# A drain of GpSimd at the end of each turn of the routed loop

## What was changed

One instruction is added to GpSimd's program, in the body of its loop and behind the scatter of the fourth tile: `drain`, at which GpSimd goes on only when its earlier instructions are done. It runs 11 times.

```diff
             with pool.Fori(0, turns) as i:
                 for t in range(4, 8):
                     gather(i, t + ahead)
                     scatter(i, t)
+                pool.drain()
             for t in range(4 * turns + 4, SLOT_TILES):
```

## The computation

```python
h = h + _L0_ffn_ref(_layernorm(h, axis=-1), ...)
# in _L0_ffn_ref, h is (3072, 512), E = 8 experts, F = 352
topk_w, topk_i = _group_limited_topk(scores)
wmat = (one_hot(topk_i, N_EXPERTS) * topk_w[..., None]).sum(axis=1)
g = einsum('th,nfh->ntf', h, gate_w)
u = einsum('th,nfh->ntf', h, up_w)
e = einsum('ntf,nhf->nth', silu(g) * u, down_w)
routed = einsum('nth,tn->th', e, wmat)
shared = silu(h @ sh_gate_w.T) * (h @ sh_up_w.T) @ sh_down_w.T
return routed + shared
```

## Baseline

| | |
|---|---|
| median of 3 runs | 853.55 us (846.64 to 859.49) |
| the profiled execution | 850.02 us, its span 848.3 us |
| mean granted clock of TensorE | 0.983 of full speed |
| TensorE matmuls busy | 753.6 us, 89% of the span |
| VectorE busy | 501.2 us, 59% |
| GpSimd busy | 351.0 us, 41% |
| ScalarE busy | 304.9 us, 36% |
| queue of GpSimd's DMAs (software) | 14,240 packets, 30.06 MB |
| chain that ended last | PE 75%, DVE 13%, DMA 3%, ACT 3%, issue 2%, POOL 1% |

### Profiler output for the unedited kernel

The page is one execution under the profiler, slowest core; times in us unless marked ns, Lnnn a source line. Parts: engine busy times, 40 slices in busy tenths (PEclk is TensorE's granted clock), DMA queues, the critical chain, the costliest instruction groups (busy, mean ns, idle before and its releaser), DMA issues.

```text
span 848.3 us, 18999 instructions
## 1 busy us (share of the span) xinstructions
PE 753.6 (89%) x6735; PEld 469.4 (55%) x6736; DVE 501.2 (59%) x929; ACT 304.9 (36%) x578; POOL 351.0 (41%) x366
## 2 busy tenths in 40 slices
PE   0059998888999999999999889999999999999993
PEld 0059996654455555554554435565665665656651
DVE  7998747587883756747952443564444444444442
ACT  6934325244234261534422322432322323223231
POOL 2087644151480130300067643545545545455432
PEclk9999999899999999999999999999999999999997
DMA  5022144045345051986361438888987777796762
GB/s 215 0 76 73 48 148 167 26 100 124 94 109 102 27 165 38 195 189 167 97 137 41 133 107 198 166 149 137 131 142 126 140 136 131 135 137 134 126 100 37
DMA packets 126894, 99.74 MB, mean 118 GB/s; under 512 B 95888, under 2 KB 96016, under 8 KB 126320
## 3 DMA queue, kind: packets, MB, share of 16 engines
q1 hardware_dynamic: 99344, 43.64, 23.9%
q0 software_dynamic: 14240, 30.06, 19.7%
q10 hardware_dynamic: 13248, 25.17, 10.8%
HBM read 48.46 MB, written 28.15 MB: 90 GB/s over the span
## 4 chain that ended last, share of the span: by engine, by line
PE 75%; DVE 13%; DMA 3%; ACT 3%; issue 2%; SPq 2%; POOL 1%; ACTq 0%; DVEq 0%; POOLq 0%
PE PS L2199 12%; PE PS L2201 12%; PE PS L2200 12%; PE PS L648 7%; PE PS L1145 7%; PE PS L1147 7%; PE PS L1146 7%; PE PS L805 3%; PE PS L2222 2%; SPq L1917 2%; DVE work L1510 1%; DVE big L1505 1%; PE PS L1300 1%; DMA big<-x_dram 1%; DVE big L1064 1%
## 5 line engine op out<-in xcount | busy, mean ns | idle before, releaser
L2199 PE MATMUL PS<-big,work 128*128 x493 | 165.0, 335 | 3.3 <-ACT work L2264 2.0
L2201 PE MATMUL PS<-big,work 128*128 x493 | 165.0, 335 | 0.0
L2200 PE MATMUL PS<-big,work 128*128 x493 | 165.0, 335 | 0.0
L2371 POOL DMA_INDIRECT out_dram<-work x55 | 88.1, 1603 | 119.9 <-DVE work L2339 61.0
L2264 ACT ACTIVATE work<-PS 128x768 f16<-128x768 f16 x55 | 44.6, 811 | 165.3 <-PE PS L2222 130.5
L1754 POOL DMA_INDIRECT slots_dram<-work x48 | 48.8, 1016 | 88.3 <-DVE work L2115 65.2
L2313 DVE SCALAR_TENSOR_TENSOR work<-work 128x352 f16<-128x352 f32 x55 | 32.2, 585 | 88.8 <-ACT work L2271 85.5
L2355 POOL DMA_INDIRECT big<-x_dram,work x55 | 55.5, 1009 | 46.6 <-POOL work L2352 43.8
L2199 PEld LDWEIGHTS PS<-big,work 128*128 128x128 f16 x493 | 48.2, 98 | 37.6 <-issue 4.6
L2201 PEld LDWEIGHTS PS<-big,work 128*128 128x128 f16 x493 | 48.2, 98 | 35.9
L2200 PEld LDWEIGHTS PS<-big,work 128*128 128x128 f16 x493 | 48.1, 98 | 33.1
(11 more groups left out here) (288 smaller groups left out, 1630.8 us busy)
## 6 DMA issues: line engine op xcount, KB each, us to landing
big<-in_weights ACTq DMA_DIRECT2D x33, 272.0 KB, 3.6
work<-in_weights ACTq DMA_DIRECT2D x31, 272.0 KB
work<-in_shared ACTq DMA_DIRECT2D x28, 256.0 KB, 3.1
x_dram<-big SPq DMA_DIRECT2D x24, 256.0 KB, 2.5
out_dram<-big SPq DMA_DIRECT2D x24, 256.0 KB, 2.7
big<-in_par SPq DMA_DIRECT2D x1, 1185.0 KB, 10.6
big<-in_c_real SPq DMA_DIRECT2D x1, 1024.0 KB, 5.7
big<-in_c_imag SPq DMA_DIRECT2D x1, 1024.0 KB, 7.7
```

The lines of the kernel that those rows point to most:

```text
L2199: pe.matmul(out, x_high, w_high, start=start, stop=False)
L2200: pe.matmul(out, x_high, w_low, start=False, stop=False)
L2201: return pe.matmul(out, x_low, w_high, start=False, stop=stop)
L2371: pool.indirect_dma_start(out_d, bass.IndirectOffsetOnAxis(ap=S_NUM[u][:, 0:1], axis=0), YO[u], None, compute_op=ALU.add).then_inc(s_add[u ...
```

## On the chip

Change in run time: +0.99%.

| | before | with the drain |
|---|---|---|
| median of 22 runs each | 850.09 us (846.09 to 861.86) | 858.94 us (853.15 to 869.50) |
| ratio, 95% interval | | 1.0099 [1.0074, 1.0124] |
| profiled execution, its span | 850.02, 848.3 us | 869.50, 867.7 us |

The kernel became 1.0% slower.

The account below looks back on a forecast made before the run. TensorE was taken to bound the kernel where the drain acts. Each drain's 1.4 us was to be absorbed, so 11 x 0 = 0 (15 us if nothing were absorbed): 853 us expected, from 845 to 861.

Parts of the forecast that it names:

- TensorE bounds the loop, and GpSimd is off the path: Between 610 and 650 us: TensorE busy 40.00 of 40.00 us, GpSimd 19.82, so GpSimd doesn't set the end while gathers run ahead.
- The drain's own cost: At each drain in GpSimd's loop: at most 0.84 us, beside 0.57 us of lost overlap, about 1.4 us per turn.
- The slack: Ahead of the same tile's scatter GpSimd waits 2.01 us, which takes up the 1.4 us per turn in full.
- Gathers asked for five tiles ahead: In the loop, even a gather 1.4 us late is asked for five tiles ahead, at 5.85 us per tile.
- the last drain leaves the end of the kernel alone: The last drain stands behind tile 47; seven scatters follow in the old order, so the kernel's end has no drain.
- The rival named: Each loop drain holds GpSimd until the scatter lands; 11 x 2.1 = 23 us reach TensorE, 877 us; slower by over 2%: 0.05.
- Its hold: At each loop drain, GpSimd held until the scatter has landed, as much as 10.1 us, from 619.23 to 629.33.
- Its free time: In each turn of GpSimd's loop, four waits, 4 x 2.01 = 8.0 us, would take up most of the hold.

## Looking back

### Why the prediction was wrong

The forecast was no change: 853 us, 845 to 861, 92% within 2%. The median of 858.94 lies in the range, but the kernel is slower by 1.0% [0.74%, 1.24%], which is clear of noise. That the range holds it is luck: it was the spread of single runs around 853.55, the median of three, and 22 runs of the kernel before give 850.09.

**The main cause.** At each drain GpSimd is held until its last scatter has landed, 3.9 to 6.7 us behind the scatter's own record. In nine turns of four tiles from the first drain on its programme takes 23.3 to 25.6 us (for example from the scatter at 614.81 to that at 638.87, 24.1), against 4 x 5.86 = 23.44 of TensorE. From the scatter of tile 7 to that of tile 47 GpSimd took 247.6 us where it had taken 235.6. Gathers come late, transposes behind them, and TensorE, which had been busy without a gap, waits: 7.7 us are lost across the loop and 5.2 behind the last drain, and 5.4 are won back at the very end, where a drain that both kernels have takes 0.80 us instead of 6.08. A kernel that only waits for the landing, with no drain in the loop, was as slow (1.0093 against 1.0099). With all the drains and a shorter programme of GpSimd, TensorE waited 0.3 us in nine turns. Two drains per turn made 895.6 us, 1.0546 of the kernel before: a loss of 48 us where one per turn costs 9, as a budget that is overrun behaves.

**TensorE bounds the loop, and GpSimd is off the path:** right for the kernel before; wrong to carry over unchanged. GpSimd was 19.8 of 40 us busy, but its records aren't its occupancy: the waits on its own semaphores between them (0.84 and 0.88 us per tile) are part of its pace.

**The drain's own cost, put at no more than 0.84 us:** this is the step that failed. It was taken from the wait between a copy and its gather, a wait on a semaphore of GpSimd's own, which says nothing of a wait for transfers. Measured: 3.9 to 6.7 us of hold, and 0.70 us even when the scatter had landed before the drain. That no row shows such a cost was a matter of the rows chosen: the trace of the kernel before holds one drain of GpSimd, which its source does not write out, at the end of GpSimd's programme (842.0), and it took 6.08 us. The Trainium skill, PSUM — Partial Sum Buffer, section "Engine vs sequencer instructions", says that "drain waits for the engine to go fully idle"; the trace goes with it, if the transfers that GpSimd began count as its work.

**The slack, put at 2.01 us of waiting ahead of each scatter, which would take up 1.4 us in full:** too large. 0.88 us of it is a fixed gap ahead of a scatter that stays when GpSimd is behind; its programme takes 4.72 us per tile without waiting, so 5.86 - 4.72 = 1.14 is free, 4.6 per turn. A hold of 3.9 alone would just fit; but behind a drain many intervals were 5.1 and not 4.72, where the scatter waited 1.1 to 1.3 us, mostly for an earlier one to land, and the first two holds were 6.7 and 5.3.

**Gathers asked for five tiles ahead, so 29 us of lead:** wrong in size. The five tiles are counted from the scatter that is made next to the gather, but TensorE begins a tile some 17.5 us ahead of that tile's own scatter. From the start of a gather to the first product of its tile it was 15.2 us at most in the kernel before, and landing and transpose take 7.9 of them, so 7.3 us are free. The first drain used them up at once: its gather was 8.0 us late, and TensorE waited 0.6. From then on the gather behind each drain started only 7.9 to 9.0 us ahead of its product, and what GpSimd's turn took too long reached TensorE. The last drain shows the landing and the transpose, in the kernel with the change, as the chain of waits (start, length, what), with the wait of TensorE of 3.3 us at its end:

```profile
825.15 1.83 POOLq L2396
826.99 3.91 issue
...
832.12 3.38 DMA big<-x_dram,work
835.52 4.41 DMA work<-big
840.05 0.32 PE PS L2199
```

The gather at 832.12 reaches TensorE 7.9 us later. So the point that the last drain leaves the end of the kernel alone was wrong too: its scatter had waited 3.8 us for an earlier one to land, the drain held GpSimd for 4.1 more, the gather behind it came 11.7 us behind the one before, and TensorE had its longest wait for it, 3.3 us. A wait costs more than itself, by the granted clock (stretches of the same kernel; the last three columns are clock, DMA share and GB/s):

```profile
836.00:840.00 4.00, 0.71 (x9) 0.43 (x7) 0.91 (x2) 0.81 (x1) 2.09 (x4) 1.00 1.03 185
840.00:844.00 4.00, 3.95 (x16) 2.03 (x17) 1.24 (x5) 0.94 (x2) 2.48 (x3) 0.63 0.78 120
844.00:848.00 4.00, 4.00 (x28) 2.41 (x27) 1.78 (x3) 0.20 (x1) 0.99 (x2) 0.94 0.56 88
```

Behind it TensorE was granted 0.63 and then 0.94 of full speed, part of the time at the lower of its two levels (1.2 GHz, not 2.4): 4 x 0.37 + 4 x 0.06 = 1.7 us more. The Trainium skill, TensorE: Matmul & The Clock Gate, section "HAM oscillation — how this bites in real kernels", describes such a drop behind waits for DMA; the trace agrees.

**The rival named, a drain that waits for the landing, 877 us:** its mechanism was the right one and deserved more than 5%. Its hold, 10.1 us, was too long: awaited by its own semaphore, the scatter has landed 3.6 to 5.0 us behind its record, so the landing that seemed to release a later scatter after 10.1 us had come long before. Its free time, 8.0 us per turn, was too large. And it didn't see the gain at the end, 5.3 us. That gain isn't free: the kernel that only waits for the landing has 6.08 us at its end, but a first hold of 4.99 us instead of 6.73, and lost 10.0 us.

### What to carry to other kernels

A drain on an engine that starts DMAs is to be priced as a wait for those DMAs, and set against the slack of the engine's whole programme per turn (its shortest interval when it is behind, here 4.72 of 5.86 us), not against its busy share or the last wait that the timeline names. Where one is needed, its place counts: between gather and scatter it cost 0.3% [0.0%, 0.7%], behind the scatter and ahead of the next gather 1.0%. The loop lost as much either way; the drain was cheaper where its hold took in a wait that the next instruction had anyway, and dearer where it came on top of one. How late a gather may be is read from its start to the first product of its tile, less its landing and its transpose (15.2 - 7.9 us here), not from the number of tiles that it is ahead.

### What the runs showed of the hardware

A scatter's record on GpSimd ends before its data moves. The DMA engines in 40 slices of 838 to 848.3 us in the kernel before, where only the last scatter runs, its record over at 838.74:

```profile
DMA  0000099459963000000000000000000000000000
```

A slice is 0.26 us, so the data moved from about 839.3 to 841.3 us. The Trainium skill, Perfetto Trace Analysis, section "DMA Instruction — SWDGE (GPSIMD)", states that such a record ends with the descriptors and not with the data, and the trace agrees.

A drain of GpSimd has a cost that goes with what was issued before it. With everything landed it took 703 ns when eight indirect DMAs lay behind the drain before it, 791 to 799 with nine, and 881 with ten (the end of the kernel whose drain stands ahead of the scatter), some 88 ns more for each; no run varied this count alone. The first drain of the kernel that awaits the landing took 6.20 us, and the one drain of every kernel without others, at its end, 6.08. By 88 ns each that would be some 70 DMAs, which is near the count ahead of the first (48 scatters of slots, 13 gathers and 8 scatters), but the end of the kernel has over 150 behind it and takes no longer. Whether the count stops there or the first drain is long for another reason is open. What it did is plain: the change moves these 5.3 us from the end, where nothing overlaps them, into the first drain of the loop, where they pass in part while the scatter lands (a hold of 6.73 us, against 4.99 with the landing alone and 10.24 with the landing first and the drain behind it).
